# One single chunk loaded first of all, and its squares' part formed ahead of VectorE's loop

**Profile.** The page is one execution under the profiler, slowest core; times in us unless marked ns, Lnnn a source line. Parts: engine busy times, 40 slices in busy tenths (PEclk is TensorE's granted clock), DMA queues, the critical chain, the costliest instruction groups (busy, mean ns, idle before and its releaser), DMA issues.

```text
span 72.6 us, 1415 instructions
## 1 busy us (share of the span) xinstructions
PE 57.4 (79%) x523; PEld 11.0 (15%) x523; DVE 37.4 (51%) x87; ACT 35.3 (49%) x37; POOL 2.1 (3%) x8
## 2 busy tenths in 40 slices
PE   0799978779779777977977887797797789799940
PEld 0212101010110100101010010111101001034910
DVE  4655562474375257347436635733753562489520
ACT  5262562464266257336526624633652572486630
POOL 7400000000000000000000000000000000000000
DMA  1999999999999999999999999999999999993000
GB/s 13 345 399 424 424 424 429 410 429 424 415 420 434 410 420 420 424 420 415 420 429 415 415 420 424 424 415 420 424 415 424 429 410 420 387 409 100 0 0 1
DMA packets 4185, 26.69 MB, mean 368 GB/s; under 512 B 468, under 2 KB 600, under 8 KB 1240
## 3 DMA queue, kind: packets, MB, share of 16 engines
q1 hardware_dynamic: 4184, 26.67, 89.5%
HBM read 26.66 MB, written 0.00 MB: 367 GB/s over the span
## 4 chain that ended last, share of the span: by engine, by line
DMA 59%; DVE 17%; PE 17%; issue 2%; ACT 0%; DVEq 0%; SPq 0%
DMA xw<-groups 59%; PE emb L277 14%; DVE sq L248 8%; DVE fsq L221 2%; DVE gz L246 2%; PE fin L277 2%; DVE sq L228 2%; PE h L328 1%; DVE ones L225 1%; DVE line L267 1%; DVE s L270 0%; ACT sig L216 0%; DVE zeros L223 0%; PE sums L277 0%; DVE y L272 0%
## 5 line engine op out<-in xcount | busy, mean ns | idle before, releaser
L200 ACT ACTIVATE sq<-xw 128x1280 f32<-128x1280 f32 x24 | 30.5, 1270 | 32.3 <-PE emb L277 27.5
L277 PE MATMUL emb<-sq,gz 128*18 128x512 f32 x200 | 27.2, 614 | 10.3 <-DVE sq L248 9.7
L277 PE MATMUL emb<-xw 128*17 128x512 f32 x192 | 26.0, 615 | 0.3
L248 DVE TENSOR_TENSOR sq<-xw 128x768 f32<-128x768 f32 x24 | 22.8, 949 | 0.0
L221 DVE SCALAR_TENSOR_TENSOR fsq<-xw 128x64 f32<-128x64 f32 x24 | 5.4, 225 | 28.1 <-PE emb L277 25.9
L277 PEld LDWEIGHTS emb<-sq,gz 128*18 128x18 f32 x200 | 4.2, 96 | 31.9 <-ACT sq L200 30.7
L277 PEld LDWEIGHTS emb<-xw 128*17 128x17 f32 x192 | 3.4, 96 | 22.5 <-DMA xw<-groups 20.8
L246 DVE TENSOR_REDUCE gz<-fsq 128x4 f32<-128x64 f32 x24 | 5.3, 222 | 0.8
L281 PE MATMUL sums<-zeros 32*128 32x128 bf16 x1 | 0.3, 284 | 1.8 <-DVE pick L227 1.8
L193 ACT ACT_TABLE_LOAD x1 | 1.3, 1283 | 0.7 <-PEq L410 0.7
L277 PE MATMUL emb<-xe,xw 128*17 128x128 f32 x32 | 1.4, 274 | 0.0
(11 more groups left out here) (42 smaller groups left out, 13.0 us busy)
## 6 DMA issues: line engine op xcount, KB each, us to landing
xw<-groups SPq DMA_DIRECT2D x23, 1058.0 KB, 8.8
xe<-ends SPq DMA_DIRECT2D x4, 256.0 KB, 9.3
xw<-first SPq DMA_DIRECT2D x1, 580.0 KB, 3.5
par<-params SPq DMA_DIRECT2D x1, 102.0 KB, 9.3
out<-y SPq DMA_DIRECT2D x1, 2.0 KB
```

The costliest lines, as they stand in the source:

```text
L200: nc.scalar.activation(sq[:, r, 0:SHARE], samples(r, 0, SHARE), ACT.Square).then_inc(act_squared, 1)
L248: nc.vector.tensor_tensor(sq[:, r, SHARE:XW], x, x, ALU.mult).then_inc(dve_squared, 1)
L277: return nc.tensor.matmul(acc, weights, data, start=False, stop=True, skip_group_check=True)
```

**Starting point.**

| | before |
|---|---|
| median of 3 runs | 74.46 us (74.33 to 74.47) |
| the profiled execution, its own time | 74.4 us |
| its span in the profile | 72.6 us |
| TensorE busy | 57.4 us (79%) |
| VectorE busy | 37.4 us (51%) |
| ScalarE busy | 35.3 us (49%) |
| HBM read | 26.66 MB |
| mean granted clock of TensorE | 1.0 |

**Reference program.**

```python
x_reg = input_data @ W_lin.T + b_lin            # input_data: 512 x 12500, f32
emb = input_data @ factors                      # factors: 12500 x 16
sum_squared = jnp.square(emb.sum(axis=1))
squared_sum = (jnp.square(input_data) @ jnp.square(factors)).sum(axis=1)
h = relu(emb @ W1.T + b1)                       # 128 units
h = relu(h @ W2.T + b2)                         # 64 units
x = x_reg + 0.5 * (sum_squared - squared_sum)[:, None] + (h @ W3.T + b3)
return (0.5 + sigmoid(x) * 5.0).squeeze()
```

**Change tried.** Single chunk 0 is sent ahead of the half filled group instead of behind the last full one, and VectorE forms its scaled squares (`part[:, 0, :]`) ahead of its loop instead of behind it. TensorE's order of work is left as it is: it takes the products of single 0 behind its loop, as before.

```diff
         @block.sync
         def _(sp):
+            sp.dma_start(xe[:, 0, :], ends[0]).then_inc(end_loaded[0], 16)
             sp.dma_start(xw[:, END_W + ENDS * W - FIRST:END_W + ENDS * W], first).then_inc(loaded[0], 16)
             for n in range(1, GROUPS):
...
-            for t in range(ENDS):
+            for t in range(1, ENDS):
                 sp.dma_start(xe[:, t, :], ends[t]).then_inc(end_loaded[t], 16)
             sp.dma_start(par[:, :], params).then_inc(par_loaded, 16)
...
             nc.vector.tensor_reduce(ge[:, 0:ENDS], fsqe[:, :, :], AX_X, ALU.add).then_inc(end_g, 1)
 
+            def scaled(out, a, t, b, op):
+                return nc.vector.scalar_tensor_tensor(out=out, in0=a, scalar=ge[:, t:t + 1], in1=b, op0=ALU.mult, op1=op)
+
+            dve.wait_ge(end_loaded[0], 16)
+            dve.wait_ge(end_g, 1)
+            scaled(part[:, 0, :], xe[:, 0, :], 0, xe[:, 0, :], ALU.mult).then_inc(part_done, 1)
+
             dve.wait_ge(rest_zeroed, 1)
...
-            def scaled(out, a, t, b, op):
-                return nc.vector.scalar_tensor_tensor(out=out, in0=a, scalar=ge[:, t:t + 1], in1=b, op0=ALU.mult, op1=op)
-
-            dve.wait_ge(end_loaded[0], 16)
-            dve.wait_ge(end_g, 1)
-            scaled(part[:, 0, :], xe[:, 0, :], 0, xe[:, 0, :], ALU.mult).then_inc(part_done, 1)
             dve.wait_ge(end_squared, 1)
```

**Effect.** Change in run time: +1.3%.

| | before | after |
|---|---|---|
| median of 5 runs | 74.36 us | 75.84 us |
| lowest to highest | 74.33 to 74.47 us | 74.98 to 76.49 us |
| the profiled execution, its own time | 74.4 us | 76.33 us |
| its span | 72.6 us | 74.5 us |

The ratio is 1.0129, 95% interval 1.0098 to 1.0161; it rests on the three lowest of the five executions after (74.98, 75.31 and 75.84 us), since the two others, at 76.33 and 76.49 us, lie over 1.5% above the lowest, and the profile shown is of one of these two. The time is outside the predicted range, and so is the middle one of the three lowest, 75.31 us. The scatter is itself a result: before, five executions lay within 0.14 us.

A forecast was written before the change was run, and what follows sets the result against it. The prediction took the loads to set the pace, at 421 GB/s with full queues, and the tail after the last group to depend on arithmetic. It summed 74.46 + 0.62 - 0.02 = 75.06 us, range 74.82 to 75.25.

The forecast's parts named there:

- every group lands 0.62 us later: Load stream: one 0.262 MB chunk sent ahead of everything delays every group's landing, the last too, by 0.62 us.
- the start may overlap better: Stream start: small first piece overlaps fixed latency better, looser tail returns TensorE's wait; about 74.5 us; faster 0.03, same 0.07.
- VectorE's early part is hidden: VectorE's front: the 0.75 us part may delay first groups, but loads issued 8.77 us before landing let the ring hide it.
- TensorE's 3.0 us from the last group's landing stay as they are: Tail: squares end 1.42 us after landing, TensorE starts products at + 1.52, in the chain without gap for 3.01 us; not shortened.
- the forecast had allowed 0.02: Tail: removing TensorE's wait for a single at 64.95 gains at most 0.05 us; the sum subtracts 0.02.

**Why the prediction was wrong, and what the chip showed instead.**

**What caused the outcome.** The change costs 1.48 us at the median (74.36 to 75.84), and 0.95 us if only the three lowest of its five executions are taken (median 75.31). It comes from two delays of the loads. The first is the displacement: a chunk moved from behind the last looped group to ahead of it makes that group land one chunk later. With the chunk sent in the middle of the stream, behind group 12, the kernel took 75.02 us against 74.47, so this part is 0.55 us. The second is a disturbed start: one of the 16 rings that carry each load lands its share of the first full group 1.6 us behind the median ring, and of the last one still 1.6 us behind; before, that distance was 0.15 and 0.25 us. This was read in the profiled execution, which took 76.33 us, and it costs 1.3 us there. In the others the second delay is taken to be what is left over: 1.48 - 0.55 = 0.93 us at the median, or 0.40 us over the three lowest. That a late ring makes the scatter of 74.98 to 76.49 us is argued, as only one execution of the change has a trace; it is borne out by the kernels tried beside it. With the chunk moved and VectorE's order left alone, an execution of 75.2 us had its last ring only 0.3 us behind the median ring. With the chunk behind the half filled group, one of 75.94 us had it 0.9 us behind. That two small loads at the start bring this about by themselves is shown by a kernel in which no chunk is moved and the half filled group merely comes in two loads: it took 76.76 us against 74.45, with three rings 1.4 to 2.4 us behind the median ring. There the other rings too were 0.56 us late at the last group with nothing displaced, so a disturbed start can cost more than its late rings alone.

In the eight profiled executions, which took 74.4 to 77.09 us, the device time is the start of the last group's products plus 10.69 to 10.73 us. So the landing of the last group accounts for every difference between them, and neither the tail nor the clock for any that can be seen.

**That every group lands 0.62 us later, the time of one chunk at 421 GB/s: right for 15 of 16 rings, wrong for the load.** The median ring of the last group was 0.60 us later, but the products of that group started 1.94 us later, at 65.64 instead of 63.70 us, since they wait for the last ring. The step that failed is this landing time, worked out from bytes at the mean rate alone. It leaves out that each ring must deliver its own sixteenth, and it puts what the new order does to the start of the stream at nothing. The term of 0.62 us itself was sound: with the chunk sent in the middle of the stream it measured 0.55 us. What the sum lacked is the late ring, 1.3 us in the profiled execution. The mean rate of the loop was the same after the change (422 against 421 GB/s), so this average does not show it.

**That the start may overlap better, the way in which the time would not rise: wrong in sign.** The start does react to the order and the sizes of the loads, but every opening that was tried was slower than the kernel before. With the chunk first and VectorE's order left alone the kernel took 75.34 us, with scatter. With the chunk in one load with the half filled group it took 75.44 us, steadily. With the chunk between the half filled and the first full group it took 76.62 us. All three have the same bytes ahead of the last group, and the median ring of their last group was 0.6 to 0.9 us later than before, so the displacement is in each.

**That VectorE's early part is hidden, as loads are issued well ahead into the four slots: right.** An added operation of the same size (0.75 us at 4.83 us) with the loads left alone gave 74.45 us against 74.47, ratio 0.9999 (0.9985 to 1.0012).

**That TensorE's 3.0 us from the last group's landing stay as they are: right.** From the start of that group's products to the end of the last chunk's products it took 3.00 us after and 3.01 before. TensorE no longer waits for a single chunk there, but the last group's squares are ready no sooner, so taking that wait away brought 0.01 us, where the forecast had allowed 0.02. The direction of the forecast was right, since the displacement alone makes the kernel slower; its size was not, and its range had no room for a ring that loses time at the start.

**What stays open.** Why a piece of 8,464 B took 1.6 us at the start, against a median of 0.32 us, is not settled. VectorE's early operation alone does not bring it about, and the moved chunk's load of 2 KB rows need not come first of all. It is not only the number of loads either, since the single larger load also left 4 of 16 rings 0.7 to 0.8 us behind the median ring, and cost 0.4 us over the displacement. A later issue of the first full group's load was not tried.

**What to carry to other kernels.**

Here the loads ran without a gap to the end, the time was set by the slowest ring and not by the mean rate, and what one ring lost at the start was not made good. In such a stream look at when a load's last share lands, and at the last slices of the GB/s row. Move work out of the tail only if what sets the tail moves with it: a chunk sent earlier delayed what landed behind it by 0.55 us, and here the tail hung on the last large group. Keep additional loads out of the opening of a saturated stream, or time each opening over several runs; here the same bytes in one load more cost 2.3 us. The Trainium skill's advice to coalesce small transfers (DMA: Bandwidth & Descriptors, section "Rules for kernel authors") points the same way, and the half filled group in one load (74.45 us) against two (76.76 us) agrees. The Trainium skill puts the size below which a transfer is mostly overhead at 64 KB (same page and section); the two loads here had 262 and 332 KB, and the split still cost 2.3 us. The chunk coalesced into the first load took away the scatter but not all of the loss.

**What was new about the hardware.**

- One piece of 8,464 B took 1,564 ns in the change, and three took 969 to 1,679 ns with the first load split, all starting 4.5 to 5.2 us after the start. The median piece took 324 ns, and before, the longest piece of a full group took 526 ns. In the change the ring hit was 1.6 us behind the median ring at the first full group, and still 1.6 us at the last, 57 us later. Mean rates hid it: 421 GB/s before and 422 after.
- Not every opening scatters. The load between the half filled and the first full group gave four of five runs between 76.57 and 76.67 us, the merged load 75.42 to 75.52 us, the change 74.98 to 76.49 us.
